# First attention's scores in pairs on row halves, and the second layer's keys made inside that loop

## The chip, the cores and the metric

The kernel runs on all 8 cores of one Trainium2 chip. Each core has TensorE (PE: matrix products out of SBUF into PSUM banks), VectorE (DVE), ScalarE (ACT), GpSimd (POOL) and SyncE (SP, which here issues the DMAs). Every core works on 2 of the 16 batch entries, with no traffic between cores. The time is that of the slowest core, in device microseconds; the median of the runs counts.

## What is computed

Four layers, each a cross attention of 100 text rows on 361 context rows (16 heads) and a mixture of 8 experts, both behind a layer norm and added with a gate:

```python
x = x + jnp.tanh(g_xattn[0]) * _L0_xattn_ref(_layernorm(x, axis=-1), ctx_1024, mask_BxS2_bk0, mask_BxS_bk0, ...)
x = x + jnp.tanh(g_ffn[0]) * _L0_ffn_ref(_layernorm(x, axis=-1), ...)
x = x + jnp.tanh(g_xattn[1]) * _L1_xattn_ref(_layernorm(x, axis=-1), ctx_1024, ctx_1024, ...)
...
# the first attention: heads of 64
dots = jnp.einsum('bhid,bhjd->bhij', q, k) * scale
dots = jnp.where(mask, dots, mask_value)
attn = jax.nn.softmax(dots, axis=-1)
out = jnp.einsum('bhij,bhjd->bhid', attn, v)
...
# the second attention: heads of 16, keys straight from the context
qh, kh, vh = (proj(q, Wq, bq), proj(k, Wk, bk), proj(v, Wv, bv))
scores = jnp.abs(jnp.einsum('bhsd,bhtd->bhst', qh, kh) / math.sqrt(D_K))
```

The second layer's keys depend on the context and weights alone, so they can be made at any time. The first mixture picks 2 of 8 experts for each row.

## The kernel before, in words

There is no scheduler. Each engine has a program of its own (`tensor_program`, `vector_program`, `scalar_program`, `pool_program`, `sync_program`), written out in the order in which it runs, and the engines meet at semaphores. `L` is the layer (0 to 3), `hh` one of 32 heads of the core's two entries (0 to 15 are the first entry's).

**Units and the ring.** What TensorE makes for another engine to fetch out of PSUM is a unit with a name: `s0.7` the scores of head 7 in layer 0, `t0.7` its turned probabilities, `k1.0.1` one of the four pieces of the second layer's keys, `out0.1` the output projection of entry 1, `xT.f0.1` the turned norm ahead of the mixture. `unit_order()` lists them all; the unit at place n uses bank n modulo 6 (`RING`), and `free(name)` lets TensorE wait until the unit 6 places ahead was fetched. A unit more, or another order, so changes which unit waits for which.

**The first attention's loop.** Queries and keys are kept as a high and a low part, so the scores of a head are three products of 362 columns over 128 rows (`split_products`, line 681). Two heads of 64 share the 128 rows of a key tile; the queries of the other head in it are zeros. For a head the chain is: TensorE scores; VectorE adds the mask's penalty and takes the largest (`largest`, L1565); ScalarE exponential and sum (`exponentials`, L1233); TensorE turns the probabilities in three pieces (`turn_probs`, L696); VectorE copies them out (`keep_probsT`, L1576); TensorE mixes values, one pair of heads at a time, out into column halves (`mix`, L809). TensorE's scores are 3 heads ahead (`AHEAD`). At heads 15 to 19 the first entry is finished: VectorE inverts the sums (L1585), ScalarE spreads them (L1199), TensorE turns them, ScalarE keeps them, VectorE multiplies (`attend`, L1605), TensorE projects (`out0.0`), and the mixing of the second entry waits for that product because it writes the same banks. The same chain closes the second entry behind the loop.

**The second layer's keys.** Behind the loop TensorE makes two of the four key units, then `out0.1`, then the other two; ScalarE adds the bias and keeps them (L1180) in `scores_kept`, the buffer that holds the loop's masked scores until then. GpSimd waits until the first mixture's places are known (`placed`), and then splits the keys into three bf16 parts in four instructions (L2236 to L2239); SyncE then moves the parts into a stack by eight DMAs.

**The first mixture.** Twenty steps (four passes over the hidden width by five groups of experts, `quad_up`). Groups 2 to 4 of a pass are overflow: VectorE (L1962, L1974) and ScalarE (L1318, L1330) copy the chosen experts' weights inside SBUF first. GpSimd is also at work in the first attention: it splits the mixture's biases (`split_bias`, L2223 to L2227) in `query_parts_or_active`.

## Time and profile before

| | |
|---|---|
| median of 3 runs | 529.93 us (525.73 to 534.13) |
| profiled execution | 525.25 us |
| its span, slowest core | 523.5 us (core 0; the others 514.4 to 520.9) |
| PE / DVE / ACT / POOL busy | 88% / 63% / 49% / 16% of the span |
| chain that ended last | PE 65%, DVE 16%, ACT 7% |

A page of the profile gives busy time, the chain of work that ended last and the costliest groups of instructions. Busy shares are means over stages with different limits, so the stage is what is read: which wait ends last there. The granted clock is that of TensorE, as a share of 2.4 GHz. All times are us from the span's start, on core 0.

### The profile page before, as it was taken

The numbers are of one execution on the slowest core, as the hardware profiler recorded it, in microseconds if no ns is written. First come the engines' busy times: TensorE is split into PE (matmuls) and PEld (weight loads), VectorE is DVE, ScalarE is ACT, GpSimd is POOL, SyncE is SP. The second block draws the span as 40 slices with busy tenths as digits, with TensorE's granted clock in tenths as the row PEclk, the third lists the DMA queues.
The fourth block names the chain that finished last, engine by engine and source line by source line (L and its number), as shares of the span: only waits on it lengthen the run. The fifth ranks groups of instructions, "written<-read, shape, count | busy, mean of one in ns | idle before, by whom it ended". The sixth has DMA issues, their size and how long they took to land.

```text
span 523.5 us, 12295 instructions; the slowest of 8 cores (514.4 to 523.5 us)
## 1 busy us (share of the span) xinstructions
PE 462.7 (88%) x4782; PEld 324.1 (62%) x4782; DVE 330.6 (63%) x868; ACT 258.3 (49%) x651; POOL 85.0 (16%) x70
## 2 busy tenths in 40 slices
PE   2979999996999996899779987998898998998895
PEld 2978787774343674787634576776553557777642
DVE  1858875639856468776788477565594746674622
ACT  3621354624466348567244336665663636864321
POOL 0310375004100029230060000042000000000000
PEclk9979999999699999779989998899998999999999
DMA  7560003299794960000029980007369989303140
GB/s 159 199 169 6 6 5 106 72 309 344 169 356 187 326 235 1 2 0 3 1 63 268 328 316 1 1 3 162 66 224 295 332 310 314 137 3 113 50 162 17
DMA packets 14173, 76.17 MB, mean 145 GB/s; under 512 B 3536, under 2 KB 4897, under 8 KB 9636
## 3 DMA queue, kind: packets, MB, share of 16 engines
q1 hardware_dynamic: 14116, 75.38, 44.5%
q8 instruction: 39, 0.64, 0.5%
q14 instruction: 18, 0.15, 0.1%
HBM read 66.30 MB, written 0.20 MB: 127 GB/s over the span
## 4 chain that ended last, share of the span: by engine, by line
PE 65%; DVE 16%; ACT 7%; issue 5%; DMA 4%; DVEq 2%; SPq 0%; ACTq 0%
PE ring L681 29%; PE ring L696 12%; PE wide L809 7%; PE wide L983 4%; DMA expert_weights<-in_experts 3%; PE wide L835 3%; PE ring L1007 3%; PE wide L828 2%; ACT weights L1233 2%; PE ring L983 2%; DVEq L1984 2%; PE ring L1117 2%; DMA expert_weights<-in_wk 1%; DVE xn L1532 1%; DVE wide_values L1962 1%
## 5 line engine op out<-in xcount | busy, mean ns | idle before, releaser
L696 PE MATMUL ring<-ident,weights 100*121 100x100 f32 (+1 forms) x404 | 70.7, 288 | 11.9 <-ACT weights L1233 11.0
L696 PEld LDWEIGHTS ring<-ident,weights 100*121 100x121 f32 (+1 forms) x404 | 58.6, 193 | 21.2 <-ACT weights L1233 16.2
L1576 DVE COPY queries_or_hidden<-ring 121x300 f32<-121x300 f32 x96 | 44.4, 464 | 31.7 <-PE ring L696 31.4
L1180 ACT ACTIVATE queries_or_hidden<-ring 128x256 f32<-128x256 f32 (+4 forms) x83 | 36.5, 442 | 49.8 <-PE ring L681 40.8
L1568 DVE TENSOR_REDUCE negmax<-ring 100x1 f32<-100x361 f32 x96 | 48.9, 523 | 10.1 <-PE ring L681 9.7
L1233 ACT ACTIVATE weights<-scores_kept,negmax 100x361 f32<-100x361 f32 x64 | 37.9, 593 | 34.2 <-DVE negmax L1565 32.8
L835 PE MATMUL wide<-ident 128*128 128x112 bf16 x662 | 53.6, 216 | 0.0
L835 PEld LDWEIGHTS wide<-ident 128*128 128x128 bf16 x662 | 40.7, 100 | 10.8 <-issue 8.0
L1233 ACT ACTIVATE weights<-ring,negmax 100x361 f32<-100x361 f32 x64 | 35.9, 563 | 14.3 <-DVE negmax L1568 14.2
L809 PE MATMUL wide<-queries_or_hidden,values 121*32 121x100 f32 x576 | 36.8, 267 | 3.7 <-issue 2.3
L681 PE MATMUL ring<-keys,queries_or_hidden 128*32 128x256 f32 (+1 forms) x272 | 35.0, 372 | 1.3 <-issue 1.1
L2214 POOL TENSOR_TENSOR x<-x,bo 100x512 f32<-100x512 f32 x5 | 6.4, 1280 | 177.0 <-DVE xn L1532 157.5
L809 PEld LDWEIGHTS wide<-queries_or_hidden,values 121*32 121x32 f32 x576 | 25.6, 116 | 12.1 <-issue 6.1
L681 PE MATMUL ring<-wide_values,queries_or_hidden 128*32 128x256 f32 (+1 forms) x320 | 32.1, 421 | 0.1
L681 PE MATMUL ring<-expert_weights,queries_or_hidden 128*32 128x256 f32 x416 | 28.7, 393 | 2.1 <-DMA expert_weights<-in_experts 2.1
L1962 DVE COPY wide_values<-expert_weights 128x512 f32 x42 | 28.3, 721 | 2.9 <-PE ring L696 2.1
L696 PEld LDWEIGHTS ring<-ident,queries_or_hidden 128*128 128x128 f32 x96 | 10.7, 143 | 26.4 <-issue 22.9
L2038 DVE COPY queries_or_hidden<-ring 128x256 f32<-128x256 f32 (+1 forms) x50 | 18.2, 364 | 12.6 <-PE ring L696 12.3
L696 PE MATMUL ring<-ident,queries_or_hidden 128*128 128x128 f32 x96 | 24.0, 316 | 0.5 <-ACT queries_or_hidden L1180 0.5
L983 PE MATMUL wide<-expert_weights,queries_or_hidden 128*32 128x256 f32 x320 | 24.0, 411 | 0.0
L681 PE MATMUL ring<-ctx_high,wk_high 128*128 128x362 f32 x32 | 11.6, 361 | 13.2 <-DVE first_low L2152 10.1
L1425 ACT ACTIVATE query_parts_or_active<-attended_or_weights 100x768 bf16<-100x768 f32 x12 | 16.2, 1348 | 11.9 <-DVE attended_or_weights L1729 6.5
(327 smaller groups left out, 944.3 us busy)
## 6 DMA issues: line engine op xcount, KB each, us to landing
expert_weights<-in_experts SPq DMA_DIRECT2D x17, 2048.0 KB, 11.6
expert_weights<-in_experts SPq DMA_DIRECT2D x8, 1536.0 KB, 16.1
keys<-key_parts SPq DMA_DIRECT2D x16, 361.0 KB, 7.6
wide_values<-key_parts SPq DMA_DIRECT2D x8, 361.0 KB, 7.5
matrices<-in_matrices SPq DMA_DIRECT2D x2, 1280.0 KB, 10.1
keys<-in_experts SPq DMA_DIRECT2D x1, 2048.0 KB, 19.9
expert_weights<-in_matrices SPq DMA_DIRECT2D x1, 1280.0 KB, 7.7
expert_weights<-in_wk SPq DMA_DIRECT2D x2, 512.0 KB, 8.5
```

The lines of the kernel that those rows point to most:

```text
L681: op = pe.matmul(o, l, r, start=first, stop=last)
L696: op = pe.transpose(o, i, ident[0:rows, 0:rows])
L809: op = pe.matmul(out, v[:, b * KT + t, c0:c0 + w], M.probsT[:, hh % 4, t * S:(t + 1) * S], start=t == 0, stop=t == KT - 1)
L835: pe.matmul(M.wide[:, bank_of_wide, 4 * S:], M.ident16[:, :], M.ident16[:, 0:512 - 4 * S], start=True, stop=True)
L983: op = pe.matmul(out[g * GROUP:(g + 1) * GROUP, :], M.hidden_qT[:, i % 2, c, g * GROUP:(g + 1) * GROUP], w[:, c, :], start=c == 0 and (las ...
L1180: act.activation(dst, src, fn, **kw).then_inc(done.sem, done.one(name))
L1233: op = act.activation(M.probs[:, hh % 4, :], source, ACT.Exp, bias=M.negmax[:, hh:hh + 1], scale=scale, accum_out=M.total[:, hh:hh + 1])
L1425: act.activation(M.qparts[:, :, :, s[0]:s[-1] + 1], M.q.rearrange("p (h d) -> p h d", d=16)[:, heads, :].unsqueeze(3).broadcast_to([S, HEA ...
L1568: dve.tensor_reduce(M.negmax[:, hh:hh + 1], source, AX.X, ALU.max, negate=True, apply_absolute_value=L == 1)\
L1576: dve.tensor_copy(M.probsT[:, hh % 4, :], bank(M, name)[0:KP, 0:KT * S]).then_inc(done.sem, done.one(name))
L1962: op = dve.tensor_copy(M.up_ring[L][:, d % 2, g, :, :].rearrange("p k h -> p (k h)"), M.weights[:, bass.ds(start, PIECE_UP)])
L2038: dve.tensor_copy(M.hidden_qT[:, (i - 1) % 2, 0:CHUNKS[L], :], bank(M, name)[:, 0:CHUNKS[L] * 128].rearrange("p (c s) -> p c s", c=CHUNKS[ ...
```

## The change

Six things, all in layer 0 and in the second layer's keys. (1) Scores are made for two heads at once (`first_scores`): the six products alternate between the upper and the lower 64 rows of the tile, each head in its own bank, and only its own 64 rows of keys and queries are used. (2) They are 4 heads ahead in place of 3, and the loop's order goes by pairs: both heads turned, then the scores of the pair two further. VectorE's order goes by pairs too: two copies, two largest. (3) The four key units are made inside the loop, behind the scores of heads 18, 20, 22 and 24's turns; ScalarE keeps them behind exponentials 21, 23, 25 and 27. (4) They are kept in `query_parts_or_active`, so ScalarE first waits until GpSimd is through with the biases there. (5) GpSimd splits them as soon as they are kept, without the wait for the mixture's places. (6) VectorE's places (which lie over that buffer) wait for the split.

```diff
...
@@ -69,7 +70,8 @@
 WEIGH_STEP = 3
 AT_PICK, AT_COUNT, AT_COUNTED, AT_PLACE = 10, 14, 14, 12
 BIAS_ROWS = PARTS * E
-KEYS_AT = {(2, 11 + 2 * n): f"k3.{n // NB}.{n % NB}" for n in range(KD * NB)}
+KEYS_AT = {(0, 18 + 2 * n): f"k1.{n // NB}.{n % NB}" for n in range(KD * NB)}
+KEYS_AT |= {(2, 11 + 2 * n): f"k3.{n // NB}.{n % NB}" for n in range(KD * NB)}
 LN_EXP = "natural_log_exp_and_others"
 
 
@@ -103,7 +105,7 @@
 
     kn2 = [(f"kn2.{n}", "dve") for n in range(NB * KT // 2)]
     kt2 = [(f"kt2.{m}.{b}", "act") for m in range(KD) for b in range(NB)]
-    after_attention = (k_units(1), kt2, [], [])[L]
+    after_attention = ([], kt2, [], [])[L]
     after_mixture = (v_units(1) + kn2, v_units(2), v_units(3), [])[L]
     return after_attention, after_mixture
 
...
@@ -178,10 +185,13 @@
     U += [(f"v0.{t}.{n}", "dve") for t, n in FIRST_VALUES]
     for L in range(LAYERS):
         score = [(f"s{L}.{hh}", "dve" if L == 0 else "act") for hh in range(HEADS_ALL)]
-        U += score[:AHEAD] + ([(f"v0.{t}.{n}", "dve") for t, n in LAST_VALUES] if L == 0 else [])
+        U += score[:scored_ahead(L)] + ([(f"v0.{t}.{n}", "dve") for t, n in LAST_VALUES] if L == 0 else [])
         for hh in range(HEADS_ALL):
-            turned, ahead = [(f"t{L}.{hh}", turned_by(L, hh))], score[hh + AHEAD:hh + AHEAD + 1]
-            U += ahead + turned if L == 1 else turned + ahead
+            if L == 0 and hh % 2 == 0:
+                U += [(f"t0.{h}", turned_by(0, h)) for h in (hh, hh + 1)] + score[hh + PAIRS_AHEAD:hh + PAIRS_AHEAD + 2]
+            elif L:
+                turned, ahead = [(f"t{L}.{hh}", turned_by(L, hh))], score[hh + AHEAD:hh + AHEAD + 1]
+                U += ahead + turned if L == 1 else turned + ahead
             U += {AT_QUERIES: stack_units(L, 1)[:1] if L else [], AT_QUERIES + 1: stack_units(L, 1)[1:] if L else [],
                   AT_SPREAD: sum_units(L, 0), AT_OUT: [] if L else [("out0.0", "dve")],
                   AT_XT: [] if L == 2 else [(f"xT.f{L}.0", "act")]}.get(hh, [])
@@ -317,7 +327,7 @@
 
     scores = sb("scores_kept", [128, 4 * C])
     M.masked = scores[0:S, :].rearrange("p (n t) -> p n t", n=4)
-    M.kT = scores[:, :].rearrange("p (m t) -> p m t", m=KD)
+    later_keys = scores[:, :].rearrange("p (m t) -> p m t", m=KD)
 
     weights = sb("weights", [128, PARTS * KD * NB * C // 2])
     halves = [(dn_ring[:, 0:GROUPS * D], dn_ring[:, GROUPS * D:]), (dn_ring, M.wset[1][:, 0:GROUPS * 2 * D]),
@@ -343,6 +353,7 @@
     M.qparts = parts[0:S, 0:HEADS * STACK * 16 // 2].bitcast(BF16).rearrange("p (h d n) -> p h d n", h=HEADS, n=STACK)
     M.places = places[0:S, :].rearrange("p (b n) -> p b n", b=NB)
     M.weighed_places = [home[0:S, 0:NB * PAIR_SLOTS].rearrange("p (b n) -> p b n", b=NB) for home in (weights, weights, scores)]
+    M.kT = [None, parts[:, 0:KD * NB * C].rearrange("p (m t) -> p m t", m=KD), later_keys, later_keys]
     M.answers = parts[:, 0:GROUPS * D].rearrange("p (q d) -> p q d", q=GROUPS)
     M.ident16 = sb("ident16", [128, 128], BF16)
     M.negmax = sb("negmax", [S, HEADS_ALL])
@@ -771,14 +782,24 @@
 
     def scores(L, hh):
         name, (b, h) = f"s{L}.{hh}", divmod(hh, HEADS)
-        if L == 0:
-            q = [pieces[h // 8][:, h % 8, b * S:(b + 1) * S] for pieces in (M.q_high, M.q_low)]
-            k = [buf[:, h // 2, b * CE:(b + 1) * CE] for buf in (M.kT0, M.kT0_low)]
-            split_products(name, bank(M, name)[0:S, 0:CE], [(*q, *k)])
-        else:
-            start = (h // 8 * NB + b) * C
-            l, r = M.qstack[:, h, b * S:(b + 1) * S], M.kstack[L][:, h % 8, start:start + C]
-            fill(name, [(bank(M, name)[0:S, 0:C], l, r, True, True)])
+        start = (h // 8 * NB + b) * C
+        l, r = M.qstack[:, h, b * S:(b + 1) * S], M.kstack[L][:, h % 8, start:start + C]
+        fill(name, [(bank(M, name)[0:S, 0:C], l, r, True, True)])
+
+    def first_scores(hh):
+
+        b = hh // HEADS
+        for n in (hh, hh + 1):
+            free(f"s0.{n}")
+        for step, (i, j) in enumerate(((0, 0), (0, 1), (1, 0))):
+            for n in (hh, hh + 1):
+                h = n % HEADS
+                rows = slice(64 * (h % 2), 64 * (h % 2) + 64)
+                q = (M.q_high, M.q_low)[i][h // 8][rows, h % 8, b * S:(b + 1) * S]
+                op = pe.matmul(bank(M, f"s0.{n}")[0:S, 0:CE], q, (M.kT0, M.kT0_low)[j][rows, h // 2, b * CE:(b + 1) * CE],
+                               start=step == 0, stop=step == 2)
+                if step == 2:
+                    op.then_inc(M.filled.sem, M.filled.one(f"s0.{n}"))
 
     def turn_probs(L, hh):
         if L < 2:
@@ -842,18 +863,26 @@
             for name, _ in stack_units(L, 0):
                 empty(name)
             pe.wait_ge(M.k_stacked, 16 * STACK * L)
-        for hh in range(AHEAD):
-            scores(L, hh)
+        for hh in range(AHEAD) if L else range(0, PAIRS_AHEAD, 2):
+            if L:
+                scores(L, hh)
+            else:
+                first_scores(hh)
         if L == 0:
             first_values(LAST_VALUES)
         else:
             keep_busy(BUSY_FIRST)
         for hh in range(HEADS_ALL):
 
-            if L != 1:
+            if L > 1:
                 turn_probs(L, hh)
-            if hh + AHEAD < HEADS_ALL:
-                if L and hh + AHEAD == HEADS:
+            if L == 0 and hh % 2 == 0:
+                for h in (hh, hh + 1):
+                    turn_probs(0, h)
+                if hh + PAIRS_AHEAD < HEADS_ALL:
+                    first_scores(hh + PAIRS_AHEAD)
+            if L and hh + AHEAD < HEADS_ALL:
+                if hh + AHEAD == HEADS:
                     for name, _ in stack_units(L, 1):
                         empty(name)
                 scores(L, hh + AHEAD)
@@ -1186,7 +1215,10 @@
     def keep_filler(name):
         _, m, b = name.split(".")
         m, b = int(m), int(b)
-        dst, src = M.kT[:, m, b * C:(b + 1) * C], bank(M, name)[:, 0:C]
+        if name == "k1.0.0":
+            act.wait_ge(M.bias_ready, 3)
+        L = int(name[2 if name.startswith("kt2") else 1])
+        dst, src = M.kT[L][:, m, b * C:(b + 1) * C], bank(M, name)[:, 0:C]
         if name.startswith("kt2"):
             keep(name, dst, src)
         else:
...
@@ -1629,9 +1661,15 @@
                 invert_sums(L, 1)
             if hh + AHEAD < HEADS_ALL and L == 1:
                 largest(L, hh + AHEAD)
-            keep_probsT(L, hh)
-            if hh + AHEAD < HEADS_ALL and L != 1:
+            if L:
+                keep_probsT(L, hh)
+            if hh + AHEAD < HEADS_ALL and L > 1:
                 largest(L, hh + AHEAD)
+            if L == 0 and hh % 2 == 0:
+                for h in (hh, hh + 1):
+                    keep_probsT(0, h)
+                for h in range(hh + PAIRS_AHEAD, min(hh + PAIRS_AHEAD + 2, HEADS_ALL)):
+                    largest(0, h)
             if hh == 1 and L == 2:
                 weigh_queries(1)
                 norm_queries(1)
@@ -1887,6 +1925,8 @@
 
     def place_own(L, entries):
 
+        if L == 0:
+            dve.wait_ge(M.k_parts.sem, M.k_parts.at("1"))
         for b in entries:
             op = dve.tensor_tensor(M.places[:, b, 0:E * GROUP].rearrange("p (e c) -> p e c", e=E),
                                    small["ranks"][:, 0:GROUP].unsqueeze(1).broadcast_to([S, E, GROUP]),
@@ -2233,10 +2273,10 @@
 
         last = f"k{L}.{KD - 1}.{NB - 1}" if L != 2 else f"kt2.{KD - 1}.{NB - 1}"
         pool.wait_ge(M.emptied["act"].sem, M.emptied["act"].at(last))
-        then(pool.tensor_copy(M.kparts[:, 0, :, :], M.kT))
-        then(pool.tensor_tensor(M.kT, M.kT, M.kparts[:, 0, :, :], ALU.subtract))
-        then(pool.tensor_copy(M.kparts[:, 1, :, :], M.kT))
-        pool.tensor_tensor(M.kparts[:, 2, :, :], M.kT, M.kparts[:, 1, :, :], ALU.subtract)\
+        then(pool.tensor_copy(M.kparts[:, 0, :, :], M.kT[L]))
+        then(pool.tensor_tensor(M.kT[L], M.kT[L], M.kparts[:, 0, :, :], ALU.subtract))
+        then(pool.tensor_copy(M.kparts[:, 1, :, :], M.kT[L]))
+        pool.tensor_tensor(M.kparts[:, 2, :, :], M.kT[L], M.kparts[:, 1, :, :], ALU.subtract)\
             .then_inc(M.k_parts.sem, M.k_parts.one(str(L)))
 
     def rotate_keys():
@@ -2284,7 +2324,6 @@
     add_row("a0", 0)
     for n in range(3):
         split_bias(n)
-    pool.wait_ge(M.placed.sem, M.placed.at(0))
     split_keys(1)
     add_row("a1", 1)
     rotate_keys()
```

How the orders stand, of each kernel apart. First TensorE around heads 14 to 18 (turning is `ring<-ident,weights`, three instructions a head; `wide<-` is the mixing; `ring<-ident,attended_or_weights` turns the sums). Before:

```order
L809 MATMUL wide<-queries_or_hidden,wide_values 64x100 x6
L696 MATMUL ring<-ident,weights 121x100 x3
L681 MATMUL ring<-keys_high,queries_high 100x362
L681 MATMUL ring<-keys_queries_low,queries_high 100x362
L681 MATMUL ring<-keys_high,queries_low 100x362
L696 MATMUL ring<-ident,attended_or_weights 128x100 x8
L696 MATMUL ring<-ident,weights 121x100 x3
L681 MATMUL ring<-keys_high,queries_high 100x362
```

And in the change:

```order
L830 MATMUL wide<-queries_or_hidden,wide_values 64x100 x6
L707 MATMUL ring<-ident,weights 121x100 x6
L799 MATMUL ring<-keys_high,queries_high 100x362 x2
L799 MATMUL ring<-keys_queries_low,queries_high 100x362 x2
L799 MATMUL ring<-keys_high,queries_low 100x362 x2
L707 MATMUL ring<-ident,attended_or_weights 128x100 x8
L830 MATMUL wide<-queries_or_hidden,wide_values 64x100 x6
```

Head 17 was turned behind the sums; now heads 16 and 17 are turned together, ahead of the next scores and of the sums.

VectorE at the same place (`RECIPROCAL` inverts the sums). Before:

```order
L1576 COPY queries_or_hidden<-ring 121x300
L1565 ISA scores_kept,negmax<-ring,weights 100x361
L1565 ISA negmax 100x1
L1585 RECIPROCAL total<-total 100x16
L1576 COPY queries_or_hidden<-ring 121x300
```

And in the change:

```order
L1608 COPY queries_or_hidden<-ring 121x300 x2
L1597 ISA scores_kept,negmax<-ring,weights 100x361
L1597 ISA negmax 100x1
L1597 ISA scores_kept,negmax<-ring,weights 100x361
L1597 ISA negmax 100x1
L1617 RECIPROCAL total<-total 100x16
L1608 COPY queries_or_hidden<-ring 121x300 x2
```

The reciprocal stands one copy and one largest later.

ScalarE from the spreading of the first entry's sums (`attended_or_weights<-total`) to the last keys, in the change:

```order
L1231 ACTIVATE attended_or_weights<-total 100x1024
L1265 ACTIVATE weights,total<-scores_kept,negmax 100x361
L1209 ACTIVATE attended_or_weights<-ring 128x400 x2
L1265 ACTIVATE weights,total<-scores_kept,negmax 100x361 x4
L1209 ACTIVATE query_parts_or_active<-ring,bk 128x361
L1265 ACTIVATE weights,total<-scores_kept,negmax 100x361 x2
L1209 ACTIVATE query_parts_or_active<-ring,bk 128x361
L1265 ACTIVATE weights,total<-scores_kept,negmax 100x361 x2
```

Before, the keys stood in one piece behind the loop, `L1180 ACTIVATE scores_kept<-ring,bk 128x361 x4`; the rows ahead of them are the same.

## Rows read from the trace of the kernel before

**Rows 1.** The chain of waits, a pair of heads in the loop: start, us, what.

```profile
66.38 0.49 PE ring L696 x3
66.87 0.50 PE ring L681 x3
67.36 0.30 PE ring L696 x3
67.66 0.49 PE ring L681 x3
68.15 0.67 PE wide L809 x12
```

**Rows 2.** Busy by stretch: length, PE, PEld, DVE, ACT, POOL, clock, DMA share, GB/s.

```profile
62.20:78.50 16.30, 16.30 (x162) 13.67 (x162) 12.66 (x44) 9.42 (x27) 13.34 (x13) 1.00 0.02 5
122.30:129.70 7.40, 4.44 (x49) 2.56 (x50) 7.08 (x11) 3.24 (x7) 5.36 (x3) 0.97 0.97 414
129.70:139.40 9.70, 9.45 (x78) 2.92 (x78) 8.95 (x24) 2.92 (x8) 3.47 (x2) 0.50 0.54 128
```

**Rows 3.** The timeline, one head from scores to turning: start, us, engine, line, what.

```profile
67.04 0.33 PE L681 MATMUL ring<-keys_high,queries_low 128*100 128x362 f32 x1
...
67.55 0.53 DVE L1565 CUSTOM_DVE_ANT_0 scores_kept<-ring,weights 100x361 f32<-100x361 f32 x1 [0.18 <-PE ring L681]
68.01 0.46 DVE L1576 COPY queries_or_hidden<-ring 121x300 f32<-121x300 f32 x1
68.13 0.60 ACT L1233 ACTIVATE weights<-scores_kept,negmax 100x361 f32<-100x361 f32 x1 [0.92 <-DVE negmax L1565]
68.75 0.56 PE L696 MATMUL ring<-ident,weights 100*121 100x100 f32 x3
```

**Rows 4.** The timeline where the first entry's sums are inverted and spread.

```profile
77.77 0.25 DVE L1585 RECIPROCAL total<-total 100x16 f32<-100x16 f32 x1
78.05 1.06 ACT L1199 ACTIVATE attended_or_weights<-total 100x1024 f32<-100x1024 f32 x1 [1.08 <-DVE total L1585]
```

**Rows 5.** The timeline where the second entry's mixing waits for the attended product.

```profile
83.36 1.05 DVE L1605 TENSOR_TENSOR attended_or_weights<-wide,attended_or_weights 128x400 f32<-128x400 f32 x2
84.56 0.73 PE L809 MATMUL wide<-queries_or_hidden,wide_values 121*64 121x100 f32 x12 [1.04 <-DVE attended_or_weights L1605]
```

**Rows 6.** The timeline behind the loop: keys, projection, moments, root, turning.

```profile
104.44 2.69 PE L681 MATMUL ring<-ctxT,matrices 128*128 128x361 f32 x8
...
106.97 3.62 PE L681 MATMUL ring<-expert_weights,attended_or_weights 128*100 128x256 f32 x16
...
110.63 0.48 DVE L1613 SCALAR_TENSOR_TENSOR x<-ring,tanh,x 100x256 f32<-100x256 f32 x1 [4.63 <-PE ring L681]
...
111.61 0.18 DVE L1522 BATCH_NORM_AGGREGATE mv<-stats 100x2 f32<-100x6 f32 x1
...
113.51 0.28 ACT L1242 ACTIVATE rstd<-mv,epsilons 100x1 f32<-100x1 f32 x1
...
114.53 0.39 PE L696 MATMUL ring<-ident,xn 100*128 100x100 f32 x2 [0.44 <-DVE xn L1532]
```

**Rows 7.** The timeline of GpSimd: the end of the last bias split.

```profile
87.43 0.60 POOL L2227 CAST up_bias<-query_parts_or_active 24x512 bf16<-24x512 f32 x1
```

**Rows 8.** The timeline at the first mixture's start, and the same copies later.

```profile
124.77 4.18 DVE L1962 COPY wide_values<-expert_weights 128x512 f32 x2
...
125.67 2.99 POOL L2237 TENSOR_TENSOR scores_kept<-scores_kept,key_parts 128x1444 f32<-128x1444 f32 x1
...
129.72 0.40 PE L681 MATMUL ring<-up_bias,bias_of_over 24*32 24x256 bf16 x4 [2.38 <-ACT wide_values L1318]
...
134.26 0.76 DVE L1962 COPY wide_values<-expert_weights 128x512 f32 x2
```

**Rows 9.** The chain of waits: a quad at either level of the clock.

```profile
129.72 2.27 PE ring L681 x20
...
142.38 1.22 PE ring L681 x20
```

5 lines of the change are left out of this document (4 added, 1 removed).

## The prediction

> **What bounds the kernel now.** I read the lines' chain of waits first, then the busy time by stretch, then the timeline at the places that the diff touches. In the first attention's loop (58.6 to 104.4 us) the chain of waits runs on TensorE without a break: of two heads it holds the turning of one (0.49 us), its scores (0.50), the turning of the other (0.30), its scores (0.49) and the mixing of a pair (0.67 to the next turning), so 2.44 us a pair of heads [rows 1], with 0.98 of it for scores. TensorE is busy for all 16.30 us of a steady stretch; VectorE for 12.66, so 1.90 a pair, and ScalarE for 9.42, so 1.41 [rows 2]. TensorE may get 0.5 us a pair faster before VectorE is the bound.
>
> The second place is the first mixture's start. GpSimd splits the second layer's keys there, 8.83 us busy [rows 2], and two VectorE copies that take 0.76 us with GpSimd quiet take 4.18; they end 0.3 us behind GpSimd's 2.99 us subtraction [rows 8]. TensorE then waits 2.38 us at its first overflow quad [rows 8] (put down to ScalarE, whose copy ended well before it started; the kept slots behind VectorE's copies are what came late), and the granted clock is 0.50 from 129.7 to 139.4, the lower of its two levels, 1.2 GHz [rows 2].
>
> **Part 1: scores in pairs.** The six products of a pair are the same size in columns but use 64 rows each, even heads one half, odd heads the other, in turns and into different banks. No row of the kernel before runs two row halves at once. Bounds: serial, 0.98 us a pair as now; halves at once, three products of 0.163, so 0.49. The weight loads give the same floor: the mixing's twelve loads of 64 columns pace it at 0.67/12 = 0.056 us [rows 1], 0.87 ns a column, so six loads of 100 columns take 0.52. The mixing itself shows two halves at once, though of columns: I take the near end, 0.52. A change of the array's shape is added (full rows to halves, ahead of the scores). A turning behind a mixing, whose output is in column halves, takes 0.49 us in the chain and one behind scores 0.30, while scores take 0.49 or 0.50 whatever follows [rows 1]: bounds 0 and 0.19. I take 0.07, nearer the row where a change costs nothing: 2.44 - 0.98 + 0.52 + 0.07 = 2.05 us a pair, and 16 pairs by 0.39 = **-6.2 us**. VectorE (1.90) stays just under it. Between a turning's start and the same head's successor two pairs on, there is slack too: largest 0.18 us after the scores end, exponential 0.58 after that starts, turning 0.62 after that [rows 3]. From the first turning of a pair: scores end at 1.4, largest 1.6 and 2.06, exponentials 2.2 and 2.8, ready at 3.4; they are wanted at 4.1 and 4.4.
>
> By the Trainium skill (TensorEngine Tiling (Array Packing), "Key Properties") a change of tiling mode drains the array. The trace neither shows nor excludes it: the 0.49 against 0.30 may be one. By the rule a pair would pay a product's tail, 0.33 - 0.163 = 0.17 us, at the added change, and the sum would be 1.6 us worse than mine.
>
> **Part 2: what the new order makes wait.** (a) On VectorE the reciprocal of the sums (heads 0 to 15) stood between two heads; now it is behind both largest scores of pair 14/15's turn. On ScalarE the spreading still stands ahead of exponential 17, and TensorE now wants head 17 turned before it issues the next scores and the sums' turning. From head 14's turning: largest at 1.6 and 2.06, reciprocal 2.52, spreading 0.28 later at 2.80 for 1.06 [rows 4], exponential 17 at 3.86, turning at 4.48. TensorE gets there at 2.3: **+2.2**. (b) Exponentials 18 and 19 now wait behind the keeping of the turned sums, which starts only after that: they are ready at 7.3 and 7.9, TensorE asks 0.4 and 0.3 sooner: **+0.7**. (c) Mixing of the second entry waits for the attended product, 1.20 us after VectorE starts it [rows 5]. VectorE starts it one largest later than before; TensorE has one keys unit in that time. The wait stays at about 1.1 us: **0**, and one unit is free. (d) At the loop's end the reciprocal is behind the copy of head 31 (0.47) and both last heads' exponentials come in a row: **+0.9**.
>
> **Part 3: the keys.** Four units leave the end of the loop; each is four records, 2.69/2 = 1.34 us of TensorE [rows 6]. One is covered as said, three lengthen a pair's step: **+4.0**. Their keeping on ScalarE (0.56 each) fits: it is busy 9.42 of 16.30. The first keeping waits for GpSimd's last bias split, whose last cast ends at 88.03 [rows 7]; exponential 22 is queued behind it. By my times the unit is ready at 83 and heads 22 and 23 are wanted at 91, so the 5 us of waiting cost nothing; the output projection (3.7 us on TensorE) covers it. Behind the last mixing, before: keys at 104.44, projection at 106.97, keys, and the turning at 114.53: 10.1 us [rows 6]. Now: attended product 0.2 behind the mixing, projection 1.20 on [rows 5], its sum 3.66 on, moments 1.16, root 0.1, norm and turning 1.02 [rows 6]: 7.3. **-2.8**. TensorE idles twice for 1.3 us there.
>
> **Part 4: the split.** GpSimd's four instructions (8.83 us) start when the last keys are kept, near 99.5, and end near 108.5. VectorE reads PSUM in that time, except for one subtraction at 107.7 that may wait 0.8 us and has 3 us behind it. The new wait ahead of the places (at about 119) has 10 us to spare. In the mixture the copies take 0.76, so the 2.38 us wait goes, and with it the reason for the clock's fall. A quad of 20 products takes 2.27 us at 0.50 and 1.22 at 1.00 [rows 9]; of the 9.70 us at the lower level [rows 2] the clock then gives back at most 9.7 x 1.05/2.27 = 4.5, and less where ScalarE's copies pace the quads. Bounds 2.4 and 6.9; a good half of the clock's part: **-5.3**. The stacking's eight DMAs move from 133 to behind the third pass's weights; their successor, the fourth pass, is asked for earlier. Nothing waits for them within 15 us.
>
> **Sum.** -6.2 + 2.2 + 0.7 + 0.9 + 4.0 + 0.4 (the loop's start, where the last values' clearing holds the third pair's bank) - 2.8 - 5.3 = -6.1 us. The profiled execution took 525.25 us (span 523.5 and 1.75 around it), so 519.1 now; it is 4.7 below the median of the three runs, 529.93. Against the median: 523.8, **524**.
>
> **Rivals.**
> 1. The halves run one after the other. For it: nothing before shows row halves at once. Against: column halves do. Then 16 x 0.46 = 7.4 us are missing, less 1.0 that the stalls (a) and (b) shrink by: no change, 530.
> 2. Slower: each product waits until the other half's is out of the array, 0.33 us apiece [rows 3] in place of 0.163. A pair costs 6 x 0.33 = 1.98 in place of 0.52: 16 x 1.46 = 23 us over the forecast, less 3 for (a) and (b), so +14: 544. It decides from about 1.0 us for a pair's scores, where the whole sum is nil.
> 3. The split's price moves instead of going (VectorE's other operations blocked, or a clock that falls anyway): -5.3 becomes 0, 529.
> 4. The 2.2 us wait at head 17, with 0.7 and 1.1 behind it, drops the clock as the 2.38 us wait did. A stretch like 129.7 to 139.4 costs 4.5 us [rows 2, 9]: 528.
> 5. More gain: the waits (a), (b) and (d) shorter than the hand count: -11, 519.
>
> **How the numbers follow.** Forecast 0.49, rival 1 0.18, rival 2 0.06, rival 3 0.08, rival 4 0.09, rival 5 0.10. Runs of one kernel spread by 4 us either side of the median, so about 2% is what a measurement can tell from no change. Below 519.3 (faster by over 2%) lie rival 5's half and a tenth to a fifth of the forecast: 0.17. Above 540.5 lies rival 2 alone: 0.05. Range 515 to 532: the forecast's own bounds (a pair at 1.98 to 2.17, the split at 2.4 to 6.9) with the spread, and rivals 1, 3 and 4.
>
> **What would show it.** Right: six score products of a pair within 0.6 us; steps of 2.05 in heads 4 to 14; one wait of 2 us at head 17; spacing of 3.3 with keys; VectorE's first weight copies at 0.76; clock 1.00 from 120 to 145. Wrong: score products 0.16 apart as before (rival 1) or 0.33 (rival 2); a granted clock of 0.5 after head 17 (4); copies still above 2 us (3). A wait at ScalarE's first kept keys that reaches TensorE would add a term that I put at nothing.

## The result, and the profile after

The changed kernel took 529.92 us (median of 32 runs), the kernel before 532.69 us in the same series (32 runs). The ratio, which leaves out the runs with a disturbed die and so says more than the medians, is **1.0085, 95% interval 1.0049 to 1.0121**: a little slower, where 1.1% less was forecast. The profiled execution took 526.39 us.

| | before | changed |
|---|---|---|
| span, slowest core | 523.5 us (core 0) | 524.6 us (core 4) |
| spans of the eight cores | 514.4 to 523.5 | 520.0 to 524.6 |
| PE / DVE / ACT / POOL busy, slowest core | 88 / 63 / 49 / 16% | 87 / 61 / 49 / 16% |
| chain that ended last | PE 65, DVE 16, ACT 7, DMA 4% | PE 63, DVE 15, ACT 7, DMA 6% |

The two pages are almost alike, because the slowest core of each is shown, and in the trace of the kernel before that is a core (core 0) whose first score product starts 5 us later than core 2's: that hides the loss. What was lost shows when a core is compared with the same core, from its first score product on. For that I took six places from the timeline of TensorE on every core: the first score product; the end of the first output projection; the turning of the norm behind the loop; the first product of the first mixture's experts; the turning of its places; the second layer's first scores. On core 2 before these are 49.23, 83.78 (80.08 + 3.70), 109.39, 117.22, 138.36 and 187.19 us. The table has the time between them, the median over the eight cores, for this pair and for all the runs below.

| us | A: first score to projection's end | B: to turning behind loop | C: to first expert product | D: to turning of places | E: to layer 2's scores | F: to the end |
|---|---|---|---|---|---|---|
| before | 34.5 | 25.6 | 7.8 | 21.1 | 48.9 | 329.9 |
| changed | 38.3 | 25.7 | 9.1 | 18.5 | 48.8 | 330.9 |
| e1 pairs alone | 39.5 | 24.3 | 7.8 | 20.4 | 48.8 | 330.2 |
| e2 keys alone | 37.1 | 26.4 | 8.3 | 18.3 | 48.8 | 329.5 |
| e3 matrices first | 36.8 | 27.2 | 8.5 | 19.9 | 48.8 | 331.9 |
| e4 stacks later | 38.4 | 26.4 | 8.7 | 17.2 | 49.2 | 332.6 |
| e5 order | 37.4 | 24.4 | 7.8 | 18.9 | 48.8 | 329.8 |
| e7 order, matrices | 31.4 | 26.2 | 7.8 | 18.7 | 48.9 | 332.4 |
| e8 order, matrices, stacks | 31.4 | 26.0 | 7.8 | 17.5 | 49.7 | 331.4 |
| e9 full rows | 39.9 | 26.4 | 8.8 | 18.7 | 48.8 | 329.9 |
| e11 e8, keys later | 31.4 | 25.4 | 7.8 | 17.5 | 49.5 | 332.1 |
| e13 pairs, order | 31.1 | 23.0 | 7.8 | 21.0 | 48.8 | 329.6 |
| e10 keys, matrices | 34.6 | 26.4 | 8.4 | 18.3 | 49.3 | 329.6 |
| e14 e1, busy at 17 | 37.0 | 24.3 | 7.8 | 20.3 | 48.8 | 329.5 |

So the change loses 3.8 us in A and 1.3 in C, and wins 2.5 in D. In B it loses nothing on five cores and 1.7 us on three (25.7 against 27.1 to 27.4). Medians of stages do not add up exactly: counted from the first score product, the median core is 4.5 us later at the turning behind the loop and 3.1 us later at the second layer's scores. F scatters by 1 to 3 us between kernels with no rule that I found, and by 3 to 5 us between the cores of one trace (327.2 to 332.4 before), so a difference of 1 or 2 us in F is not resolved by one trace each.

**The pair's step came out nearly as forecast.** Chain of waits of the changed kernel, core 4, one pair: start, us, what.

```profile
61.31 0.81 PE ring L707 x6
62.12 0.67 PE ring L799 x6
62.79 0.67 PE wide L830 x12
```

The turning of two heads takes 0.81, the six score products 0.67 and the mixing 0.67, so 2.14 us where it was 2.44 [rows 1] and 2.05 was forecast.

**The wait at head 17 is there too.** Timeline of core 4: VectorE's reciprocal, ScalarE's spreading and the exponential queued behind it, the turning; then what came of it, the keys' first unit, the mixing and the first projection.

```profile
72.44 0.25 DVE L1617 RECIPROCAL total<-total 100x16 f32<-100x16 f32 x1
72.72 1.05 ACT L1231 ACTIVATE attended_or_weights<-total 100x1024 f32<-100x1024 f32 x1 [2.06 <-DVE total L1617]
73.68 0.58 ACT L1265 ACTIVATE weights<-scores_kept,negmax 100x361 f32<-100x361 f32 x1
...
74.41 0.56 PE L707 MATMUL ring<-ident,weights 100*121 100x100 f32 x3 [1.90 <-ACT weights L1265]
...
82.03 2.77 PE L692 MATMUL ring<-ctxT,matrices 128*128 128x361 f32 x4 [2.54 <-DMA matrices<-in_matrices]
84.73 1.27 PE L830 MATMUL wide<-queries_or_hidden,wide_values 121*64 121x100 f32 x12
85.93 4.37 PE L692 MATMUL ring<-expert_weights,attended_or_weights 128*100 128x256 f32 x16
```

The 1.90 us are the wait worked out as 2.2 from [rows 4]. Two things come behind it that the sum did not have. The key unit takes 2.77 us, where one at the full clock takes 1.41, and the mixing 1.27 where it takes 0.67: the clock is at 1.2 GHz. And TensorE **waits 2.54 us for the load of the second layer's matrices**. Timeline of SyncE, core 4:

```profile
64.73 10.02 SPq L597 DMA_DIRECT2D query_parts_or_active<-in_up_bias  x2
74.80 0.35 SPq L558 DMA_DIRECT2D matrices<-in_matrices  x1
```

SyncE issues that load at 74.80 and no sooner, since it stands in its program behind three loads of biases, and the second and the third wait until GpSimd has split the one before. In the kernel before it landed just as late (issued at 73.43 on core 2) and nobody saw it: the keys were made at 99.

**The clock.** Busy by stretch, 70 to 90 us, core 2 (length, PE, PEld, DVE, ACT, POOL, clock, DMA share, GB/s), kernel before:

```profile
70.00:90.00 20.00, 18.95 (x170) 15.79 (x168) 13.14 (x43) 10.06 (x29) 10.35 (x10) 1.00 0.19 69
```

and the changed kernel:

```profile
70.00:90.00 20.00, 18.10 (x104) 12.50 (x100) 8.26 (x27) 6.75 (x19) 10.04 (x10) 0.74 0.20 69
```

1.00 on all eight cores before, 0.74 to 0.83 on all eight now. A share of 0.74 of 20 us means about 10 us at the lower level. On seven cores the clock falls in the wait at head 17 or within 2.0 us of its end. On core 4 it does not: there it falls at 80.5, in the wait for the load, so the slow rows of core 4 above come of that wait.

**The loss in C is the clock's too.** At the loop's end TensorE now stands idle three times for 1.2 us, for the spread sums, the attended product and the norm (0.54, none and 0.43 before, core 2). Busy by stretch from the turning behind the loop to the first expert product, core 4, before:

```profile
108.73:116.56 7.83, 6.32 (x87) 5.70 (x87) 5.80 (x29) 2.73 (x5) 0.00 (x0) 1.00 0.97 286
```

and changed:

```profile
115.96:125.51 9.55, 9.08 (x86) 8.72 (x87) 6.71 (x31) 2.72 (x5) 0.00 (x0) 0.64 0.99 313
```

Before, the clock in C is 1.00 on all eight cores. Now it is 0.64 to 0.81 on six, whose C is 8.7 to 9.7 us; on the other two (cores 1 and 2) it is 1.00 and C takes 7.8 us as before.

**Behind the loop** the keys are gone, but TensorE stands idle for the attended product and on three cores (1, 2 and 6) the projection runs at the lower level for a part. Timeline of core 2:

```profile
106.88 5.38 PE L692 MATMUL ring<-expert_weights,attended_or_weights 128*100 128x256 f32 x16 [1.20 <-DVE attended_or_weights L1637]
...
114.53 0.39 PE L707 MATMUL ring<-ident,xn 100*128 100x100 f32 x2 [1.19 <-DVE xn L1564]
```

The same projection took 3.62 [rows 6], and takes 3.70 on core 4. These are the three cores whose B is longer.

**In the mixture** the two copies take 0.75 us now, and no longer 4.18 [rows 8]. But another thing is late. Chain of waits, core 2, from the end of a VectorE addition to its next weight copy (start, us, what; DVEq is VectorE's sequencer):

```profile
127.47 0.29 DVE queries_or_hidden L2034
...
127.95 1.02 issue
...
129.26 1.68 DVEq L2024
...
131.35 0.07 DVE wide_values L2002
```

L2024 (L1984 before) loads the numbers of the slots' owners into registers, which address the copies. The view of that line (count: least, median, largest ns), core 2, 112 to 145 us, before:

```profile
L1984 DVEq TENSOR_LOAD <-pair_at_routed x6: 303/310/548, 117.9 to 127.4; - x6
```

and changed:

```profile
L2024 DVEq TENSOR_LOAD <-pair_at_routed x6: 319/596/1675, 123.0 to 132.8; - x6
```

TensorE waits 2.82 us before the overflow quad that needs this copy; the longest such wait of a core is 0.8 to 3.2 us on the eight cores. The kernel before had a gap in its transfers there (DMA share 0.26 from 124 to 128, as GpSimd was still splitting); in the changed one the stacking of the split keys, eight transfers, runs through it (share 1.02).

### The profile page after: what moved, and what is told of

Read it like the earlier page. It is cut to its first block, busy times and chain, and to the rows that moved or that the text cites. A ratio compares the mean times of both kernels' runs of the same rounds, so it can differ in the third digit from the quotient of the medians.

```text
span 524.6 us, 12310 instructions; the slowest of 8 cores (520.0 to 524.6 us)
## 1 busy us (share of the span) xinstructions
PE 458.8 (87%) x4782; PEld 319.9 (61%) x4782; DVE 320.6 (61%) x868; ACT 256.1 (49%) x651; POOL 85.0 (16%) x70
## 4 chain that ended last, share of the span: by engine, by line
PE 63%; DVE 15%; ACT 7%; DMA 6%; issue 5%; DVEq 3%; ACTq 0%; SPq 0%
PE ring L692 25%; PE ring L707 12%; PE wide L830 6%; PE wide L1012 4%; PE wide L856 3%; DMA expert_weights<-in_experts 3%; PE ring L1036 3%; DVEq L2024 2%; PE wide L849 2%; PE ring L799 2%; PE ring L1012 2%; PE ring L1146 2%; ACT weights L1265 1%; DMA matrices<-in_matrices 1%; ACT query_parts_or_active L1457 1%
## 5 line engine op out<-in xcount | busy, mean ns | idle before, releaser
L707 PE MATMUL ring<-ident,weights 100*121 100x100 f32 (+1 forms) x404 | 68.3, 288 | 11.3 <-ACT weights L1265 10.2
L707 PEld LDWEIGHTS ring<-ident,weights 100*121 100x121 f32 (+1 forms) x404 | 56.7, 193 | 20.6 <-ACT weights L1265 15.0
L1608 DVE COPY queries_or_hidden<-ring 121x300 f32<-121x300 f32 x96 | 43.2, 462 | 33.0 <-PE ring L707 32.4
L856 PE MATMUL wide<-ident 128*128 128x112 bf16 x662 | 55.3, 221 | 0.0
L1600 DVE TENSOR_REDUCE negmax<-ring 100x1 f32<-100x361 f32 x96 | 48.9, 524 | 10.0 <-PE ring L692 9.4
L856 PEld LDWEIGHTS wide<-ident 128*128 128x128 bf16 x662 | 42.4, 103 | 10.7 <-issue 7.0
L692 PE MATMUL ring<-keys,queries_or_hidden 128*32 128x256 f32 (+1 forms) x272 | 36.1, 386 | 1.3 <-issue 1.1
L830 PEld LDWEIGHTS wide<-queries_or_hidden,values 121*32 121x32 f32 x576 | 25.7, 116 | 11.9 <-issue 5.9
L692 PE MATMUL ring<-wide_values,queries_or_hidden 128*32 128x256 f32 (+1 forms) x320 | 30.1, 392 | 0.1
L2002 DVE COPY wide_values<-expert_weights 128x512 f32 x42 | 21.9, 568 | 7.7 <-issue 7.7
L707 PEld LDWEIGHTS ring<-ident,queries_or_hidden 128*128 128x128 f32 x96 | 10.5, 141 | 26.2 <-issue 20.6
L2078 DVE COPY queries_or_hidden<-ring 128x256 f32<-128x256 f32 (+1 forms) x50 | 18.3, 365 | 12.9 <-PE ring L707 12.5
L1274 ACT ACTIVATE rstd<-mv,epsilons 100x1 f32<-100x1 f32 (+1 forms) x15 | 4.4, 294 | 36.6 <-DVE mv L1554 36.6
```

The lines of the kernel that those rows point to most:

```text
L692: op = pe.matmul(o, l, r, start=first, stop=last)
L707: op = pe.transpose(o, i, ident[0:rows, 0:rows])
L830: op = pe.matmul(out, v[:, b * KT + t, c0:c0 + w], M.probsT[:, hh % 4, t * S:(t + 1) * S], start=t == 0, stop=t == KT - 1)
L856: pe.matmul(M.wide[:, bank_of_wide, 4 * S:], M.ident16[:, :], M.ident16[:, 0:512 - 4 * S], start=True, stop=True)
L1600: dve.tensor_reduce(M.negmax[:, hh:hh + 1], source, AX.X, ALU.max, negate=True, apply_absolute_value=L == 1)\
L1608: dve.tensor_copy(M.probsT[:, hh % 4, :], bank(M, name)[0:KP, 0:KT * S]).then_inc(done.sem, done.one(name))
```

## The experiments

Every kernel computes the whole reference and only moves work; e14 adds products that nothing reads. Ratios are to the kernel before, on the same chip; the experiments ran on four chips. Code is cut where `...` stands, and a cut shows the edit against the changed kernel where nothing else is said.

**e1, pairs alone.** The keys back behind the loop, in `scores_kept`, split behind the places.

```diff
-KEYS_AT = {(0, 18 + 2 * n): f"k1.{n // NB}.{n % NB}" for n in range(KD * NB)}
...
-    after_attention = ([], kt2, [], [])[L]
+    after_attention = (k_units(1), kt2, [], [])[L]
...
+    pool.wait_ge(M.placed.sem, M.placed.at(0))
     split_keys(1)
```

> Only the scores in pairs; the keys of the second layer are made behind the loop, kept in scores_kept and split after the placing, as in the kernel before. Theory: of the change's two halves this one loses inside the loop. Sixteen pairs give 16 x 0.3 = 4.8 us back (pair step 2.44 to 2.14 us), the wait at the turning of head 17 (1.9 us, seen on every core of the changed kernel) takes 1.9, TensorE's clock falls to 1.2 GHz behind that wait and takes about 3.5 us more up to the end of the first output projection, and 0.9 to 1.2 us stand at the end of the loop: +1 to +2 us, ratio 1.002 to 1.004. Rival (my prediction's sum, with no fall of the clock): -6.2 + 2.2 + 0.7 + 0.9 + 0.4 = -2.0 us, ratio 0.996.

Measured: two comparable runs, too few for a ratio. By stage A is +5.0 against before, B -1.3, D -0.6: +2.9 us where the second layer's scores start. The pairs lose inside the loop even with no key in it. Without a key unit to cover it, the wait for the attended product is 2.30 us (1.04 before [rows 5]). Busy by stretch, core 2:

```profile
70.00:90.00 20.00, 15.80 (x94) 11.90 (x96) 6.80 (x22) 6.23 (x17) 9.78 (x10) 0.66 0.19 69
```

The clock is 0.66 there. It falls in the wait at head 17 or within 2.1 us of its end on seven cores; on core 6 it holds through the same 1.90 us and falls only behind the 2.30 us.

**e2, keys alone.** The change's parts 3 to 6 without the pairs; the cut is against the kernel before.

```diff
-KEYS_AT = {(2, 11 + 2 * n): f"k3.{n // NB}.{n % NB}" for n in range(KD * NB)}
+KEYS_AT = {(0, 18 + 2 * n): f"k1.{n // NB}.{n % NB}" for n in range(KD * NB)}
+KEYS_AT |= {(2, 11 + 2 * n): f"k3.{n // NB}.{n % NB}" for n in range(KD * NB)}
...
-    pool.wait_ge(M.placed.sem, M.placed.at(0))
     split_keys(1)
```

> Only the keys: scores one head at a time as before, the four key units in the loop, kept in the query parts, split by GpSimd as soon as they are there. Theory: the loop grows by three to four units of 1.34 us (4.0 to 5.4 us), what stands behind it shrinks by about 3 us, the copies of the weights go from 4.2 us for two back to 0.76 us, but the eight transfers of the keys' stacks now run while ACT and DVE load the owners' numbers, which takes 1.0 to 1.7 us for a load instead of 0.3, so that the mixture gains only about 1 us: +0 to +2 us, ratio 1.000 to 1.004. Rival (my prediction): the earlier split is worth its 5.3 us, so +4.0 - 2.8 - 5.3 = -4.1 us, ratio 0.992.

Measured: **1.0088 (1.0062 to 1.0114)**. A +2.6, B +0.8, C +0.5, D -2.8. The keys alone lose as much as the whole change, and A is longer in both: the halves' losses do not add up, they lie in the same stretch. TensorE waits 1.4 to 3.7 us for the matrices here. On core 5 the clock holds through 2.64 us of it; on cores 1 and 2 it falls behind 2.16 and 2.42 us. So the length of a wait alone does not decide it.

**e3, matrices first.**

```diff
+    load("matrices_1", M.wset[1][:, :], A["matrices1"])
     sp.dma_start(M.bias_whole, A["up_bias"][0]).then_inc(M.bias_loaded, 16)
...
-    sp.wait_ge(M.filled.sem, M.filled.at(f"v0.{NB * KT - 1}.1"))
-    load("matrices_1", M.wset[1][:, :], A["matrices1"])
```

> The changed kernel with the load of the second layer's matrices issued by SP ahead of the three bias loads instead of behind them. Theory A: the load that lands at 79 to 82 us is what drops the clock and costs the loop 5 us: ratio to the changed kernel 0.99, to the kernel before 0.999. Theory B (which I hold): TensorE waited for it on two cores of eight only (2.5 and 0.5 us), and the clock had already fallen at the turning of head 17 on the others; the wait goes but the time hardly moves: -0.5 to -1 us, ratio to the kernel before 1.007.

Measured: **1.0179 (1.0135 to 1.0223)**, slower than the change itself. Neither theory had this: the 1280 KB now hold back the first bias. GpSimd takes it up 11.5 us after the first score product on core 0, where it was 6.0. Timeline of core 0, end of GpSimd's last bias, ScalarE keeping the first key unit, TensorE:

```profile
89.06 0.60 POOL L2266 CAST up_bias<-query_parts_or_active 24x512 bf16<-24x512 f32 x1
89.69 0.56 ACT L1208 ACTIVATE query_parts_or_active<-ring,bk 128x361 f32<-128x361 f32 x1 [11.09 <-POOL up_bias L2266]
90.40 2.14 PE L691 MATMUL ring<-ctxT,matrices 128*128 128x361 f32 x3 [3.73 <-ACT query_parts_or_active L1208]
```

ScalarE stands 11.09 us at its wait for the biases, the exponentials are queued behind it, and TensorE waits 3.73; B is 33.9 us on this core and 25.7 to 30.6 on the others. That is the wait which the prediction "put at nothing". In the changed kernel ScalarE waits for the biases too (6.20 us on core 0), but no wait of TensorE comes of it.

**e4, stacks later.** SyncE sends the keys' stacks behind the wait for the first pass.

```diff
-    stack_keys(1)
...
     for half in range(2):
         load_half(0, 3, half)
+    stack_keys(1)
```

> The changed kernel with the eight transfers of the keys' stacks issued behind the wait for the first pass of experts and its two loads, instead of at 113 us. Theory: the loads of the owners' numbers on ACT and DVE between 123 and 134 us fall from a median of 0.6 (at most 1.7) us to 0.3 us, TensorE's wait of 2.8 us before the second quad goes, and 3 to 4 us come back: ratio to the kernel before about 1.001. Rival: the loads are slow because of the experts' weights, which still run; nothing changes, 1.0085.

Measured: 1.0144 (1.0035 to 1.0254), too wide to say more than "not faster". The stage is plain: D 17.2 us (18.5 changed), and on core 2

```profile
L2024 DVEq TENSOR_LOAD <-pair_at_routed x6: 304/310/550, 126.2 to 133.7; - x6
```

The loads are back at 310 ns beside full traffic of the experts' weights, so it was the stacks. TensorE's wait before its next overflow quad is 0.30 us (2.82 in the changed kernel). The gain in D is 1.3 us all the same and not 3 to 4, since core 2 was one of the worst: the longest such wait of a core was 0.8 to 3.2 us in the changed kernel and is 0.5 to 0.6 here.

**e5, order.** The sums' places moved on ScalarE and VectorE, nothing taken away.

```diff
-            if hh == AT_SPREAD:
+            if hh == (AT_SPREAD if L else AT_SPREAD + 1):
                 spread_sums(L, 0)
-            if hh == AT_SPREAD + (behind if L else 1):
+            if hh == AT_SPREAD + 3 - (L == 1):
                 keep_sums(L, 0)
...
                 for h in (hh, hh + 1):
                     keep_probsT(0, h)
+                if hh == AT_SPREAD - 2:
+                    invert_sums(0, 0)
+                if hh == AT_SPREAD + 2:
+                    attend(0, 0)
```

(and `invert_sums(0, 1)` ahead of the last two copies.)

> The changed kernel with the sums of entry 0 put in another place on ACT and DVE, nothing taken away: ACT spreads them behind the exponential of head 17 instead of ahead of it and keeps the turned sums behind head 19's; DVE inverts them ahead of the pair's maxima and multiplies the attended values ahead of the maxima of heads 22 and 23; at the loop's end the same for entry 1. Theory (the wait at head 17 lets TensorE's clock fall): the wait of 1.90 us goes to under 0.4 us, the clock stays at 2.4 GHz up to the load of the matrices at 79 to 82 us, and from the first score to the end of the first projection it takes 35 to 36.5 us instead of 38.2; the load's wait then shows on more cores and can still drop the clock. Ratio to the kernel before 1.003. Rival (the wait is only its own 1.9 us and the clock falls on its own): 37 us, ratio 1.006 or more.

Measured: 1.0023 (0.9964 to 1.0082). The wait at head 17 is gone, but TensorE then comes to the keys sooner and waits the longer for the load; core 2:

```profile
78.86 2.67 PE L692 MATMUL ring<-ctxT,matrices 128*128 128x361 f32 x4 [4.06 <-DMA matrices<-in_matrices]
```

3.9 to 6.0 us on the eight cores, and the clock falls there (2.67 us for the unit). A is 37.4, worse than the 35 to 36.5 I expected. One wait stood in for the other.

**e7, order and matrices.** As e5, and the load directly behind the second bias load.

```diff
         sp.dma_start(M.bias_whole, A["up_bias"][n]).then_inc(M.bias_loaded, 16)
+        if n == 1:
+            load("matrices_1", M.wset[1][:, :], A["matrices1"])
...
-    sp.wait_ge(M.filled.sem, M.filled.at(f"v0.{NB * KT - 1}.1"))
-    load("matrices_1", M.wset[1][:, :], A["matrices1"])
```

> As the run before it, and the load of the second layer's matrices is issued right behind the second of the three bias loads (at about 65 us instead of 75), where it holds back neither of the first two and lands before head 18. Theory: with both waits gone the clock stays up through the loop; from the first score to the end of the first projection 34 to 35 us (34.55 before: +1.34 for a key unit, -2.9 for eight pairs, +0 to 1 for what is left of the waits), to the turning behind the loop 58 to 60 us (60.2 before, 64.6 changed): ratio 0.998 to 1.000. Rival: the fall of the clock is due to the keys' products themselves, and the stage stays above 63 us: 1.006.

Measured: **0.9962 (0.9918 to 1.0006)**. A is 31.4 us on every core, 6.9 less than in the changed kernel and 3 less than I expected; the turning behind the loop 57.6 us from the first score (64.6 changed, 60.2 before). These two waits and the clock behind them are the whole loss of A. B is 26.2 (25.7 changed): the bias wait of e3 now shows on every core, 1.3 to 1.8 us, and 3.1 on one.

**e8, the stacks later as well** (e7's and e4's edits together).

> As the run before it, and the keys' stacks are sent behind the first pass of experts, so that the loads of the owners' numbers run beside the experts' weights alone. Theory: the mixture's first stage (first product of the experts to the turning of the places) takes 17.2 us instead of 18.5 (21.1 before), and the whole comes out ahead of the kernel before: ratio 0.992 to 0.996. Rival: what the mixture gains is lost behind it, 0.999.

Measured: 0.9979 (0.9938 to 1.0020). D 17.5, about as expected, the second layer's scores 5.2 us earlier than before; but E and F take 2.3 us more than before. The rival had that. Where F loses it I did not find.

**e9, full rows.** Each product on 128 rows, in the change's order.

```diff
-                rows = slice(64 * (h % 2), 64 * (h % 2) + 64)
+                rows = slice(0, 128)
```

> The changed kernel in its own order of pairs, but each product takes all 128 rows (the queries of the other head are zero), as in the kernel before, so that no two run beside each other. Theory (the halves do overlap): a pair's scores take 1.0 us instead of 0.67 and the pair's step 2.48 instead of 2.14 us; 16 pairs x 0.33 = 5 us more, ratio to the kernel before 1.018. Rival (my first rival: the halves run one after the other and the shorter step comes from the order in pairs): no change from the changed kernel, 1.0085.

Measured: 1.0123 (1.0083 to 1.0163). Chain of waits, core 2:

```profile
62.80 0.98 PE ring L799 x6
63.77 0.67 PE wide L830 x12
64.44 0.81 PE ring L707 x6
```

0.98 against 0.67: the halves do run beside each other, and that is worth 0.31 us a pair. The ratio is only 0.4 to 0.6% above the changed kernel's, though (1.0085, and 1.0059 in e12), not 1%, and A is longer by 1.5 us, where its twelve pairs make 3.7. Two things give it back. TensorE reaches the keys later and no longer waits for their load. And the clock: from 70 to 100 us it is 0.89 to 1.00 on the eight cores, in the changed kernel 0.83 to 0.89, though the wait at head 17 is nearly as long (1.75 us for 1.90). Whether the slower step or the 0.15 us keeps the clock up is not shown; that the waits alone decide the fall was too simple.

**e11, keys later.** As e8; key units at heads 18, 22, 24 and 26, the first kept behind exponential 23.

```diff
-KEYS_AT = {(0, 18 + 2 * n): f"k1.{n // NB}.{n % NB}" for n in range(KD * NB)}
+KEYS_AT = {(0, 18 if n == 0 else 20 + 2 * n): f"k1.{n // NB}.{n % NB}" for n in range(KD * NB)}
...
```

> As the version with sums, matrices and stacks all moved, and the keys' units of the loop stand at heads 18, 22, 24 and 26 instead of 18, 20, 22 and 24, with ACT keeping the first behind the exponential of head 23 instead of 21: GpSimd ends its bias parts at 82 to 85 us, and in the version before TensorE waited 1.5 to 3.1 us there (on one core the clock fell as well). Theory: from the end of the first projection to the turning behind the loop it takes 24.5 us instead of 25.9 on all cores, and no core loses its clock there; ratio to the kernel before 0.992 to 0.995. Rival: the gain is given back by the later split or in the layers behind, 0.998.

Measured: 0.9999 (0.9960 to 1.0039). No core lost its clock in B, which took 25.4 (24.5 expected), and the second layer's scores start 6.1 us earlier than before. In its compared runs the median core has a span of 514.3 us (518.4 before), the slowest of eight 521.0 (521.6): the time is that of the slowest, and the rival was right. The intervals of e7, e8 and e11 overlap, so no order among the three is shown.

**e6 and e13, pairs with the order.** e1 with e5's edit; the keys are out of the loop. e6 first:

> Only the scores in pairs (keys behind the loop, as before), with the sums' places on ACT and DVE moved. Theory: this is the pairs' own worth, unspoiled: from the first score to the end of the first projection 31 us (34.55 before, 39.5 with pairs alone), to the turning behind the loop 54.5 to 55.5 us (60.2 before), ratio to the kernel before 0.990 to 0.993. Rival: the clock falls in the loop all the same, as TensorE has less to do in a pair's step, ratio above 0.997.

Its trace has A 31.1, B 23.0, D 21.1; of its runs two are comparable, too few for a ratio. The same kernel again:

> The pairs alone with the sums' places on ACT and DVE moved, once more, since only two of its runs could be compared. Theory: the 6.1 us that its trace was ahead of the kernel before at the turning behind the loop stay to the end: ratio 0.987 to 0.991, clearly faster than the kernel before and than the version with the keys in the loop as well. Rival: part of it is given back in the layers behind, 0.994 to 0.998.

Measured: **0.9876 (0.9856 to 0.9896)**, the lowest ratio of all, 1.2% below the kernel before and clear of its interval and of the changed kernel's. Timeline of core 2: reciprocal, spreading, the turning of the sums, the next two heads, and the second entry's mixing.

```profile
68.91 0.24 DVE L1614 RECIPROCAL total<-total 100x16 f32<-100x16 f32 x1
69.19 1.05 ACT L1228 ACTIVATE attended_or_weights<-total 100x1024 f32<-100x1024 f32 x1 [0.20 <-DVE total L1614]
71.18 0.91 PE L706 MATMUL ring<-ident,attended_or_weights 100*128 100x100 f32 x8
72.68 0.88 PE L706 MATMUL ring<-ident,weights 100*121 100x100 f32 x6
75.24 0.74 PE L829 MATMUL wide<-queries_or_hidden,wide_values 121*64 121x100 f32 x12 [1.00 <-DVE attended_or_weights L1634]
```

From 67 to 80 us the only wait of TensorE left is the 1.00 us that the kernel before has there too [rows 5]. And by stretch:

```profile
70.00:90.00 20.00, 19.00 (x192) 14.98 (x191) 14.25 (x47) 10.53 (x35) 9.49 (x10) 1.00 0.29 93
```

**e10, keys with the matrices' load moved** (e2 with e7's edit).

> Only the keys in the loop and the early split (scores head by head), with the load of the matrices moved behind the second bias load. Theory: the wait for the matrices (seen on most cores with the keys alone) goes, the first projection ends at 35 us from the first score (37.1 with the keys alone, 34.55 before); the keys kept late by the bias still cost one core or another a wait; ratio to the kernel before 1.000 to 1.003. Rival: the load was not the cause, 1.0088 as with the keys alone.

Measured: **0.9955 (0.9918 to 0.9992)**, a little better than either theory. A 34.6. Moving that one load took the keys alone from 1.0088 to 0.9955, each against the kernel before on its own chip. The traces account for 2.3 us of it up to the second layer's scores (2.5 of them in A); the rest of the 1.3% they do not show.

**e12, the changed kernel beside them.**

> The changed kernel again, beside the runs above on one chip. Both theories: ratio to the kernel before 1.005 to 1.012.

Measured: 1.0059 (1.0002 to 1.0116).

**e14, the wait filled.** e1, with 34 products that nothing reads where TensorE waits for head 17.

```diff
                 for h in (hh, hh + 1):
+                    if h == AT_SPREAD + 1:
+                        keep_busy(34)
                     turn_probs(0, h)
```

> The pairs alone (keys behind the loop, sums where they were), and TensorE runs 34 products that nothing reads (1.9 us at 2.4 GHz) ahead of the turning of head 17, where it would wait 1.90 us. The wait stays, only its idleness goes. Theory (idleness at head 17 drops the clock): the clock stays up to the first projection on all cores, and from the first score to its end it takes 36 us instead of 39.5. Rival (the clock falls for another reason, as the longer wait of 2.3 us for the attended values): no change, 39.5 us.

Measured in one run: A 37.0 us where e1 has 39.5; 70 to 90 us on core 2:

```profile
70.00:90.00 20.00, 16.91 (x158) 12.98 (x158) 9.13 (x30) 7.06 (x20) 10.43 (x10) 0.91 0.19 69
```

0.91, against 0.66 in e1. Head 17 is turned as late as it was, only the idleness ahead of it is gone, and 2.5 us come back: that much of the loss was the clock's. On all eight cores the clock now falls only in or behind the second wait (2.30 us for the attended values); so both theories have a part.

## Why the prediction was wrong

The forecast's sum was -6.1 us; measured by stage it is +3.1 us at the second layer's scores, and 0.85% at the end.

- **Part 1, the pair's step.** 0.59 for the six products was forecast, 0.67 measured, so 2.14 and not 2.05 a pair: -4.8 in place of -6.2. The halves run at once (e9), rivals 1 and 2 are out. The term that was short is the change of the array's shape: in the timeline of core 4 the first two products of a pair start 0.25 us ahead of the next two (74.89, 75.14) and the last two 0.26 ahead of what follows (75.31, 75.57), where between them it is 0.17, so 0.08 going in and 0.09 coming out; I had 0.07 in all. The Trainium skill (TensorEngine Tiling (Array Packing), "Key Properties") states that changing the tiling mode drains TensorE; by the estimate from that rule the sum was 1.6 us worse than mine. The trace, 1.4 worse, agrees with it.
- **Part 2.** (a) 1.90 us for 2.2. (b) 0.55 for 0.7, on the cores with a full clock. (c) 2.30 us without the unit (e1), near the 1.1 and the 1.34 of a unit that I had; in the changed kernel nothing of it is left, as the unit and the wait for the load cover it. (d) The last sums' turning waits 1.20 us where it waited 0.54 before (core 2), so 0.7 for 0.9. **What failed is what I let these waits cost**: their own length, with a chance of 0.09 for the clock (rival 4). The clock fell on all eight cores. By A of e1 and e13 waits and clock together cost 8.5 us; the waits' own length is 1.90 and 1.30 of it, so I estimate 5.3 for the clock. The 1.3 us lost in C are the same step: behind the loop I had "TensorE idles twice for 1.3 us there" and nothing for the clock, which fell behind these waits on six cores.
- **Part 3, the keys.** +4.0 was about right (1.41 a unit at full clock). Missed altogether: that **a unit moved earlier needs its inputs earlier**. I followed the unit's bank, its keeper and its buffer, but not the load of its weights, one line in SyncE's program. It cost TensorE 0 to 2.5 us of waiting in the changed kernel, and 3.9 to 6.0 as soon as the other wait was mended (e5). The bias wait, put at nothing, was nothing only as long as the matrices were late (e3, e7). The -2.8 behind the loop came out as -2.9 on five cores (7.2 us for 10.1 [rows 6]) and as -1.2 on core 2 (105.68 to 114.53), where the projection at the lower clock takes 1.7 us more.
- **Part 4, the split.** The copies did go to 0.75 us, so rival 3 is out as I put it. The Trainium skill (SBUF — State Buffer, "SBUF: two separate sides") states that the port pair shared by VectorE and GpSimd is an exclusive lock, which the first to start holds for its whole instruction. The trace agrees: two copies take 4.18 us with GpSimd at work, 0.75 without. But D gave 2.5 us in place of 5.3. The failed sentence is "Nothing waits for them within 15 us", of the eight stacking transfers: nothing waits for them, but VectorE's and ScalarE's register loads run beside them and get slower. e4 gave 1.3 us in D back by moving them alone. And the fall of the clock that I counted on winning back (9.7 us, [rows 2]) is as long only on three cores of the eight (0, 6 and 7); it is 6.8 us on three and 3.4 on two, so there was less to win on most cores.

So three steps failed: what the waits cost beyond their length, the inputs of work moved earlier, and what the moved stacking runs beside. Rival 4 named the right mechanism with its 4.5 us, near the 5.3 of e1 and e13, and got 0.09. A slip without consequence: by the terms given, the chance of a time below 519.3 adds up to 0.10 to 0.15, not 0.17. What stays open: why the clock falls behind one stretch and not behind another of the same length in the same kernel; and why F takes 2 us more in e8 and e11, and so why the keys in the loop, with these waits mended, end at 0.9999 while the pairs without them end at 0.9876.

## What to carry to other kernels

When work is moved earlier, list everything it reads and find in each queue's order when that arrives; a load that nobody waits for today may land one stage too late. In a loop that keeps TensorE at 100%, a new wait of 2 us can cost more than twice its length, since the clock may fall behind it (e1 and e13: 3.2 us of waits, 8.5 us lost): look for the engine order (spreading ahead of the next exponential, here) that removes it before anything else is added. Mend one wait, and the next one, till then hidden, takes its place (e5, e3), so judge a change only with all of them gone. Ask too what the transfers of the moved work will now run beside (e4); and read the same core in both traces, not the slowest of each.
